# Four chained graph-attention layers on one core: masked scores as two parts, memsets as wait carriers, and another stage order

### What does this kernel compute?

```python
# L0 (alpha 0.1); L2 the same with alpha 0.2 and only the 16 largest weights of a row kept
e = leaky_relu(s1[i] + s2[j], alpha)
e = where(adj == 0, -1e9, e)
h = elu(softmax(e) @ (x @ W))

# L1, three times (alpha 0.2)
e = leaky_relu(si[i] + sj[j] + b, 0.2)
e = where(adj + I > 0, e, -inf)
h = layernorm(x + softmax(e) @ x) * g1 + beta1
x = layernorm(h + gelu(h @ W1 + b1) @ W2 + b2) * g2 + beta2

# L3: 8 heads of 32, masked softmax attention, relu, output projection
```

### Which lines change?

Three things change.

The scores of a masked layer are split in two. With z = s[i] + t[j], leaky(z) = alpha z + (1 - alpha) relu(z); the part alpha s[i] is constant along a row and leaves the softmax unchanged, so it is dropped. The factors are folded into the weights once. VectorE subtracts the mask from the broadcast scores in PSUM (`zs`, `masked_targets`), ScalarE makes the rectified part into the buffer `PT` (`zs`, `rectified_part`), and VectorE adds the two and finds the row's extreme in the same pass (`mx`, `masked_max`), which is directly the exponential's bias except in L2. The first evictions of transposed weights, which also write `PT`, wait for the layer's last maximum.

`hold` gives way to `mark`, a one-element memset per partition, in these stages of VectorE: `mx`, `tk`, `kp`, `sx`, the layer norms and L3's scores. L3's scores have one per four reductions, behind the last of the four matmuls, where there was one `hold` for each.

The stage order is new. The GELU stages of one batch stand in 13 groups with exponentials between them in the list before, and in 11 in the new one.

```diff
     HALF = [
-        ("middle", "L0", "v1"), ("ending", "L1.2", "hT0 ha0 sum1 norm1 f100 f101 hT1"),
-        ("middle", "L0", "bc zs0"), ("ending", "L1.2", "ha1"), ("middle", "L0", "mx0"),
-        ("ending", "L1.2", "f102"), ("middle", "L0", "zs1"), ("ending", "L1.2", "f103"),
-        ("middle", "L0", "exp0 mx1"), ("ending", "L1.2", "f200"), ("middle", "L0", "exp1 pT0 pT1"),
-        ("ending", "L1.2", "f110"), ("middle", "L0", "agg0"), ("ending", "L1.2", "f201 f111"),
+        ("middle", "L0", "v1"), ("ending", "L1.2", "hT0"), ("middle", "L0", "bc"),
+        ("ending", "L1.2", "sum1 norm1 f100 f101 hT1 f102"), ("middle", "L0", "zs0 zs1"),
+        ("ending", "L1.2", "f103 f200"), ("middle", "L0", "exp0 mx0"), ("ending", "L1.2", "f110 f201"),
+        ("middle", "L0", "mx1 pT0 pT1"), ("ending", "L1.2", "f111"), ("middle", "L0", "exp1 agg0"),
+        ("ending", "L1.2", "ha0"), ("middle", "L0", "pT2 pT3"), ("ending", "L1.2", "f202 ha1"),
...
+            def scale_scores(w, key):
+                dve.tensor_scalar(w[:, :, D], w[:, :, D], 1.0 - ALPHA[key], None, ALU.mult).then_inc(folded[key], 1)
+                dve.tensor_scalar(w[:, :, D + 1], w[:, :, D + 1], ALPHA[key], None, ALU.mult).then_inc(folded[key], 1)
...
+            places = itertools.cycle(range(32))
+            def mark():
+                at = next(places)
+                dve.memset(marked[:, at:at + 1], 0.0)
...
-            def leaky_relu(half):
+            def masked_targets(half):
                 def stage(s, it, key):
                     pos = pos1 if key in L1K else pos0
+                    u = Use(s, it, f"bc {key}")
+                    dve.wait_ge(u.filled, u.turn)
                     for t in tiles(half):
-                        dve.wait_ge(summed.sems[s], summed.value(it, key, t))
-                        hold(dve)
+                        last = dve.tensor_tensor(T[s][:, t, :], u.bank[:], pos[s][:, t, :], ALU.subtract)
+                        last.then_inc(masked_out.sems[s], 1)
+                    if half == 1:
+                        dve.wait_ge(masked_out.sems[s], masked_out.value(it, key, NT - 1))
+                        dve.sem_inc(u.evacuated, 1)
+                return stage
+            def masked_max(half):
+                def stage(s, it, key):
+                    for t in tiles(half):
+                        dve.wait_ge(rectified.sems[s], rectified.value(it, key, t))
+                        mark()
+                        there = (T[s][:, t, :], T[s][:, t, :], PT[s][:, t, :])
                         if key == "L2":
-                            dve.tensor_tensor_reduce(T[s][:, t, :], T[s][:, t, :], pos[s][:, t, :], 1.0, LOWEST,
-                                                     ALU.subtract, ALU.max, row_max[s][:, t:t + 1]).then_inc(max_done.sems[s], 1)
+                            dve.tensor_tensor_reduce(*there, 1.0, LOWEST, ALU.add, ALU.max, row_max[s][:, t:t + 1])\
+                                .then_inc(max_done.sems[s], 1)
                         else:
-                            dve.tensor_tensor_reduce(T[s][:, t, :], T[s][:, t, :], pos[s][:, t, :], 1.0, HIGHEST,
-                                                     ALU.add, ALU.min, neg_row[s][:, t:t + 1]).then_inc(max_done.sems[s], 1)
-                    for t in tiles(half):
-                        dve.wait_ge(max_done.sems[s], max_done.value(it, key, t))
-                        if key == "L2":
-                            dve.tensor_scalar(neg_row[s][:, t:t + 1], row_max[s][:, t:t + 1], -1.0, None, ALU.mult)\
-                                .then_inc(neg_row_ready.sems[s], 1)
-                        dve.scalar_tensor_tensor(T[s][:, t, :], T[s][:, t, :], ALPHA[key], T[s][:, t, :], ALU.mult,
-                                                 ALU.max if key == "L2" else ALU.min).then_inc(lrelu_done.sems[s], 1)
-                        if key == "L2":
-                            dve.wait_ge(neg_row_ready.sems[s], neg_row_ready.value(it, key, t))
-                            hold(dve)
-                        dve.scalar_tensor_tensor(neg_max[s][:, t:t + 1], neg_row[s][:, t:t + 1], ALPHA[key],
-                                                 neg_row[s][:, t:t + 1], ALU.mult, ALU.min).then_inc(neg_max_ready.sems[s], 1)
+                            dve.tensor_tensor_reduce(*there, -1.0, HIGHEST, ALU.add, ALU.min, neg_max[s][:, t:t + 1])\
+                                .then_inc(max_done.sems[s], 1)
+                    if key == "L2":
+                        for t in tiles(half):
+                            dve.wait_ge(max_done.sems[s], max_done.value(it, key, t))
+                            dve.tensor_scalar(neg_max[s][:, t:t + 1], row_max[s][:, t:t + 1], -1.0, None, ALU.mult)\
+                                .then_inc(neg_max_ready.sems[s], 1)
...
                     if t % 2:
                         u = Use(s, it, f"pT {key}", t)
+                        if t == 1:
+                            dve.wait_ge(max_done.sems[s], max_done.value(it, key, NT - 1))
                         dve.wait_ge(u.filled, u.turn)
...
                 dve.wait_ge(stats_ready.sems[s], stats_ready.value(it, key, half))
-                hold(dve)
+                mark()
...
+                    if part == 0:
+                        last = HeadUse(s, it, HPC - 1, f"scores {q}")
+                        dve.wait_ge(last.filled, last.filled_at)
+                        mark()
                     for r in range(2 * part, 2 * part + 2):
                         n = HPC * q + r
                         use = HeadUse(s, it, r, f"scores {q}")
-                        dve.wait_ge(use.filled, use.filled_at)
-                        hold(dve)
...
-            def sums(half):
-                def stage(s, it, key):
-                    u = Use(s, it, f"bc {key}")
-                    act.wait_ge(u.filled, u.turn)
+            def rectified_part(half):
+                def stage(s, it, key):
                     for t in tiles(half):
-                        last = act.activation(T[s][:, t, :], u.bank[:], ACT.Identity, bias=target_score(s, key, t),
-                                              scale=1.0 if key == "L2" else -1.0)
-                        last.then_inc(summed.sems[s], 1)
-                    if half == 1:
-                        act.wait_ge(summed.sems[s], summed.value(it, key, NT - 1))
-                        act.sem_inc(u.evacuated, 1)
+                        act.wait_ge(masked_out.sems[s], masked_out.value(it, key, t))
+                        act.activation(PT[s][:, t, :], T[s][:, t, :], ACT.Relu, bias=target_score(s, key, t),
+                                       scale=(1.0 - ALPHA[key]) / ALPHA[key]).then_inc(rectified.sems[s], 1)
```

More of the change, by code:

```diff
@@ L1 @@
 from contextlib import ExitStack
+import itertools
 import concourse.bass as bass
@@ L213, in build @@
         row_max = pair("row_max", [P, NT])
-        neg_row = pair("neg_row", [P, NT])
         neg_max = pair("neg_max", [P, NT])
@@ L312, in place_of @@
             return (r + 1) % HPC if q % 2 == 0 and q else r
-        neg_max_ready = signal("neg_max_ready", [(k, NT) for k in ATT])
-        summed = signal("summed", [(k, NT) for k in ATT])
+        neg_max_ready = signal("neg_max_ready", [("L2", NT)])
+        rectified = signal("rectified", [(k, NT) for k in ATT])
         max_done = signal("max_done", [(k, NT) for k in ATT])
-        neg_row_ready = signal("neg_row_ready", [("L2", NT)])
         edge_step = signal("edge_step", [("L0", 2)])
         topk_step = signal("topk_step", [("L2", 3 * NT)])
-        lrelu_done = signal("lrelu_done", [(k, NT) for k in ATT])
+        masked_out = signal("masked_out", [(k, NT) for k in ATT])
         row_summed = signal("row_summed", [(k, 2 * NT) for k in L1K[1:]])
@@ L340, in build @@
         x1_shifted = signal("x1_shifted", [("L1", 1)])
+        marked = sb("marked", [P, 32], BF16)
         def hold(eng, name="vector"):
@@ L400, in build @@
         N_CONSTS = 8
-        N_FOLDED = {"L0": 2 * DC + 1, "L2": 2 * DC} | {L1K[0]: 4} | {k: 7 for k in L1K[1:]}
+        N_FOLDED = {"L0": 2 * DC + 2, "L2": 2 * DC + 2} | {L1K[0]: 5} | {k: 8 for k in L1K[1:]}
         block = ctx.enter_context(nc.Block())
@@ L602, in wait_weights @@
                     dve.wait_ge(folded[key], 2 * DC)
-                    dve.tensor_scalar(w0_sb[:, :, D], w0_sb[:, :, D], -1.0, None, ALU.mult).then_inc(folded[key], 1)
+                    scale_scores(w0_sb, key)
                 elif key == "L2":
                     fold_sources(wg_sb, [PT2[:, 0, 2 + half, :] for half in range(2)], DC)
+                    dve.wait_ge(folded[key], 2 * DC)
+                    scale_scores(wg_sb, key)
                 else:
@@ L611, in wait_weights @@
                     if l == 0:
-                        dve.tensor_scalar(aw_sb[:, :, 0], aw_sb[:, :, 0], -1.0, None, ALU.mult).then_inc(folded[key], 1)
```

(44 more changed lines are left out.)

### What does the profiler show before the change?

The page is one execution under the profiler, slowest core; times in us unless marked ns, Lnnn a source line. Parts: engine busy times, 40 slices in busy tenths (PEclk is TensorE's granted clock), DMA queues, the critical chain, the costliest instruction groups (busy, mean ns, idle before and its releaser), DMA issues.

```text
span 3773.6 us, 60010 instructions
## 1 busy us (share of the span) xinstructions
PE 3307.7 (88%) x18240; PEld 2566.8 (68%) x18240; DVE 2461.5 (65%) x7151; ACT 2196.3 (58%) x4349; POOL 773.1 (20%) x1052
## 2 busy tenths in 40 slices
PE   6689989898999899989998899889989898999866
PEld 4577766766667677666766677677766766667653
DVE  3466676666757666676666767666676666766654
ACT  2256556665565756656665565756656665565623
POOL 1212122121311222121121211222121121211210
PEclk8899999999999999999999999999999999999989
DMA  5000000000000000000000000000000000000000
GB/s 138 1 1 12 7 12 7 7 7 7 12 7 6 7 7 12 8 12 7 7 7 7 12 7 6 7 7 12 7 12 7 1 12 7 12 7 1 1 6 6
DMA packets 39858, 40.24 MB, mean 11 GB/s; under 512 B 7264, under 2 KB 38240, under 8 KB 39520
## 3 DMA queue, kind: packets, MB, share of 16 engines
q1 hardware_dynamic: 31072, 27.68, 2.5%
q0 software_dynamic: 8448, 8.39, 1.5%
HBM read 36.07 MB, written 8.39 MB: 12 GB/s over the span
## 4 chain that ended last, share of the span: by engine, by line
PE 49%; issue 23%; DVE 12%; ACT 12%; POOL 3%; DVEq 0%; DMA 0%; POOLq 0%; ACTq 0%; SPq 0%
PE acc L1210 11%; PE work L1234 9%; PE acc L1248 7%; PE acc L1314 3%; PE work L1151 3%; ACT PT L1044 3%; PE acc L1283 3%; PE acc L1295 2%; POOL rstd L515 2%; PE work L1122 2%; PE work L1263 2%; PE work L1195 2%; ACT L1044 2%; DVE T L697 2%; PE acc L1343 2%
## 5 line engine op out<-in xcount | busy, mean ns | idle before, releaser
L1234 PE MATMUL work<-XT,w_sb 128*128 128x256 f32 x3072 | 732.7, 384 | 36.6 <-DVE XT L821 15.0
L515 POOL TENSOR_TENSOR rstd<-var_eps,minus_half 128x2 f32<-128x2 f32 x320 | 225.2, 704 | 2601.2 <-DVE var_eps L773 2601.0
L1248 PE MATMUL acc<-w_sb,gT 128*128 128x256 f32 x3072 | 724.7, 383 | 0.0
L1234 PEld LDWEIGHTS work<-XT,w_sb 128*128 128x128 f32 x3072 | 557.7, 190 | 168.0 <-ACT gT L1026 35.4
L1248 PEld LDWEIGHTS acc<-w_sb,gT 128*128 128x128 f32 x3072 | 575.7, 192 | 95.7 <-issue 22.8
L1026 ACT ACTIVATE gT<-work,b_sb 128x256 f32<-128x256 f32 x768 | 342.3, 472 | 209.1 <-PE work L1234 201.6
L1210 PE MATMUL acc<-X,PT 128*128 128x256 f32 x1536 | 378.0, 402 | 24.7 <-ACT PT L994 24.1
L1210 PEld LDWEIGHTS acc<-X,PT 128*128 128x128 f32 x1536 | 305.0, 202 | 98.0 <-issue 31.1
L1026 ACT ACT_TABLE_LOAD x198 | 254.0, 1283 | 3.5
L757 DVE COPY PT<-work 128x512 f32<-128x512 f32 x160 | 109.6, 685 | 222.9 <-PE work L1195 221.2
L764 DVE BATCH_NORM_STATS2 stats<-R 128x6 f32<-128x256 f32 x640 | 240.9, 418 | 11.0
(11 more groups left out here) (155 smaller groups left out, 5955.3 us busy)
## 6 DMA issues: line engine op xcount, KB each, us to landing
HX<-in_x SPq DMA_DIRECT2D x16, 512.0 KB, 3.8
pos<-in_adj POOLq DMA_DIRECT2D x16, 512.0 KB, 5.7
out<-X SPq DMA_DIRECT2D x32, 256.0 KB, 2.1
w_sb<-in_L_gnn_W SPq DMA_DIRECT2D x6, 1024.0 KB, 8.6
g_sb<-in_L_gnn_g SPq DMA_DIRECT2D x6, 128.0 KB, 6.5
awr_sb<-in_L_gnn_attn_w SPq DMA_DIRECT2D x2, 256.0 KB, 7.8
c_sb<-in_L_gnn_beta SPq DMA_DIRECT2D x3, 128.0 KB, 4.3
PT<-in_L_gnn_b SPq DMA_DIRECT2D x3, 128.0 KB, 5.8
```

The costliest lines, as they stand in the source:

```text
L515: pool.tensor_tensor(rstd[s][:, half_rows(half)], var_eps[s][:, half_rows(half)], minus_half[:], ALU.pow)\
L1234: last = pe.matmul(u.bank[:, 0:HN], w1_sb[:, l, c, f * P:(f + 1) * P], XT[s][:, c, half * HN:(half + 1) * HN], start=(c == 0), stop=(c == ...
L1248: last = pe.matmul(acc[s][half][:, i, :], gT[s][:, f, i * P:(i + 1) * P], w2_sb[:, l, f, :], start=(f == 0 and i == 0), stop=(f == FC - 1) ...
```

### What were the times without the change?

| what | value |
|---|---|
| time, median of 3 (lowest to highest) | 3777.41 us (3774.29 to 3780.37) |
| span of the profiled execution | 3773.6 us |
| TensorE matmul busy | 3307.7 us (88%), 18240 instructions |
| VectorE busy | 2461.5 us (65%), 7151 instructions |
| ScalarE busy | 2196.3 us (58%), 4349 instructions |
| GpSimd busy | 773.1 us (20%) |
| chain that ended last | PE 49%, issue 23%, DVE 12%, ACT 12%, POOL 3% |
| mean granted TensorE clock | 0.969 |

### Did it help?

Change in run time: -6.3%.

The changed kernel took 3539.86 us (3537.44 to 3541.92) against 3778.89 us for the kernel before in the same comparison: a ratio of 0.9366, with a 95% interval of 0.9352 to 0.9379. That is 239 us less.

A forecast was written before the change was run, and what follows sets the result against it. The prediction took TensorE's matmuls (3307.7 of 3773.6 us) as the bound, with only 466 us of waits winnable. Terms of 25 us (table switches) and 15 us (chain, norm waits) made 40 us less: 3737 us, range 3665 to 3800 us.

The forecast's parts named there:

- TensorE sets the pace, and only its 466 us of waits can be won: TensorE: unchanged matmuls fill 3307.7 of the 3773.6 us span; only the other 466 us, waits for ScalarE or VectorE, can shrink.
- The order: two table switches fewer per batch, a third of 78 us of ScalarE's time reaching TensorE, 25 us: ScalarE: 11 GELU groups per batch instead of 13 save some 60 table loads, 78 us; perhaps a third reaches TensorE, 25 us.
- The order's placement, together with the shorter chain, 15 us: TensorE's waits for the exponential (56.2 us) and norms (53.0 us): shorter chain and reordered norm waits give another 15 us.
- VectorE's load stays within 65 us less and 92 us more: VectorE: leaky pass (225.2 us) and negated maximum (64.6 us) go; subtraction (225 us) and memsets (at most 157 us) come.
- the bound of 144 ns: VectorE's new memsets: about 1,090, each at most the small negation's 144 ns, cost 157 us as an upper bound.
- 707 was assumed: VectorE's subtraction out of PSUM: 320 tiles at the leaky pass's 707 ns give the 225 us back.
- From VectorE's side, no gain from the memsets: VectorE: memsets replace about 1,540 semaphore instructions not counted as busy; no gain expected from its busy time as such.
- The split scores shorten the chain from three passes to one, but add a crossing to ScalarE: Between rectified part and exponential: two passes fewer, about 0.9 us per tile; a further ScalarE crossing gives part back.
- The way to the other side: memsets and ordering hold back the normalizations, 3810 us: VectorE's normalizations: held back, they become new matmul waits through in-order queues, ending at 3810 us; chance of slower 0.24.

### Why was the prediction right in direction and wrong in size?

The main cause of the 239 us is the new stage order. With the order alone, the kernel took 3620.84 us, 157 us less than before, and with the old order put back into the changed kernel it took 3880.69 us, 103 us more than before. The order gains mainly by where stages stand in the in-order queues, and more of it behind L3's first query stage than ahead of it: with the new order only from that stage on, the kernel took 3666.73 us, 113 us less, and the idle time ahead of five groups of L3's matmuls fell from 146.7 to 56.0 us; with it only up to that stage, 3713.08 us, 67 us less. Which moves of stages within the list count was not tried.

- *TensorE sets the pace, and only its 466 us of waits can be won.* The frame held: the waits fell to 259 us, and 207 us of the span's 234 came from them. The matmuls' own busy time fell by another 26 us, from 3307.7 to 3281.3 us, which the frame had counted as fixed; the mean granted clock was no higher for it (0.969 before, 0.961 after).
- *The order: two table switches fewer per batch, a third of 78 us of ScalarE's time reaching TensorE, 25 us.* This was about right as a term, though its reason, that ScalarE is mostly waiting, was not (it was busy 58% of the span): with the two switches put back under the new order, the kernel took 3640.43 us, 20 us more. The Trainium skill's page "ScalarE: Activation LUTs", in the section "Table sets: the hidden batching unit", advises doing all functions of one set before switching; the trace agrees in that the loads at the GELU line fell from 198 to 168, at 1283 ns each, and the run prices it at 20 us.
- *The order's placement, together with the shorter chain, 15 us.* This is the step that failed. The forecast looked at two waits of TensorE, 56.2 us for the exponential and 53.0 us for normalized rows, and took a little from each. The other 30 groups of waits, of at most 39.1 us each, were left out. Placement alone was worth about 137 us (157 less 20). With only the order changed, the two waits fell to 20.6 and 33.5 us, 55 us together, more than the forecast took. More still came from L3, whose waits the forecast did not speak of: 70.2 us ahead of its score matmuls, 24.7 us ahead of its projection, 20.0, 16.9 and 14.9 us ahead of three more groups. These five had 146.7 us before and 69.2 us with the order alone, 77.5 of the 136 us by which all of TensorE's idle time fell. A new list moves all of them at once, some the other way: the wait for L1's scores grew from 12.6 to 42.7 us.
- *VectorE's load stays within 65 us less and 92 us more.* It did: 2468.1 us against 2461.5 us. The memsets took 59 ns each, well under the bound of 144 ns, and the subtraction 682 ns where 707 was assumed. But the low price did not show as a lower load, since other passes became longer: the normalization into `HX` took 187.3 us in all instead of 118.8 us.
- *From VectorE's side, no gain from the memsets.* Wrong. The semaphore instructions were known not to be counted as busy, and their price was not looked for in the idle column: 0.149 us idle ahead of each normalization's aggregate, 0.043 us with a memset. Memsets alone gained 26 us in the kernel before, 28 us under the new order (3620.84 to 3593.18 us), and 61 us in the changed kernel (3600.91 to 3539.86 us), each time with one wait in place of four ahead of L3's score reductions. About 45 of the 61 us are left between runs of an equal granted clock.
- *The split scores shorten the chain from three passes to one, but add a crossing to ScalarE.* Both were there, and the order decided which one won, but the gain did not come where it was forecast. Under the new order and the memsets the split is worth 53 us (3593.18 to 3539.86 us): ScalarE's exponentials wait 29.1 us for their bias instead of 57.1 us, yet TensorE's wait for the exponentials does not fall (20.1 and 22.5 us). Of TensorE's waits, that for L2's kept weights fell, from 27.2 to 9.4 us, and 30 us of the gain in the traces are matmul busy time. Under the old order the split costs 128 us (3752.41 to 3880.69 us): ScalarE then stands still ahead of each second half, 93.6 us in all, for a subtraction that VectorE does behind the first half's maximum, with GELU work queued behind it.
- *The way to the other side: memsets and ordering hold back the normalizations, 3810 us.* It did not come about as a loss. TensorE's wait for normalized rows at its transposes fell from 53.0 to 31.2 us, though the normalization into `HX` became longer and the wait for L1's scores, made from such rows, grew from 12.6 to 39.7 us.

Added one after another to the kernel before, as order, then scores, then memsets, the parts give 157, 20 and 61 us. The parts are not additive: with the memsets ahead of the scores, they give 157, 28 and 53 us.

### What carries over to other kernels?

In a kernel of in-order queues, price a new stage order by all waits of the engine that sets the pace, summed, and not by the two largest: here TensorE stood 466 us, almost all of it in 32 groups of waits, and a new list alone brought that down to 330 us. A change of dataflow and the order of its stages are one change: with the memsets in both, the split scores gained 53 us with the order made for them and lost 128 us in the old one. An instruction that is not counted as busy can still have a price, and here it was found in the idle time of the instruction behind it.

### What was not expected of the hardware?

A VectorE pass became longer while its form stayed the same. The normalization into `HX` took 413 ns per tile before and 626 ns after (118.8 and 187.3 us in all; 639 ns with the order alone). In the timeline of the kernel after, VectorE first, then GpSimd, start us and us:

```profile
1892.98 0.74 DVE L803 TENSOR_SCALAR HX<-R,mean_var,rstd 128x256 f32<-128x256 f32 x2 [0.80 <-POOL rstd L512]
1900.06 1.53 DVE L803 TENSOR_SCALAR HX<-R,mean_var,rstd 128x256 f32<-128x256 f32 x2 [0.80 <-POOL rstd L512]
```

```profile
1892.26 0.69 POOL L512 TENSOR_TENSOR rstd<-var_eps,minus_half 128x2 f32<-128x2 f32 x1 [5.94 <-DVE var_eps L798]
1899.34 0.69 POOL L512 TENSOR_TENSOR rstd<-var_eps,minus_half 128x2 f32<-128x2 f32 x1 [6.39 <-DVE var_eps L798]
1899.99 1.46 POOL L520 TENSOR_TENSOR R<-HX,g_sb 128x256 f32<-128x256 f32 x2
```

The pair of tiles took 0.74 us while GpSimd stood still, and 1.53 us while GpSimd multiplied two other tiles by the gain. Counted over the whole trace of the kernel after, 146 of the 320 passes overlap such a multiplication or the addition behind it and take 884 ns on average, and the other 174 take 410 ns; in the kernel before, none of the 320 overlaps one. That the two engines get in each other's way is read from these overlaps and was not tried by itself.

A table switch cost its load and little more. Of the kernel before, ScalarE's timeline:

```profile
1856.31 1.26 ACT L972 ACTIVATE T<-work,V 128x512 f32<-128x512 f32 x2
1857.59 1.28 ACT L1026 ACT_TABLE_LOAD   x1
1858.89 0.84 ACT L1026 ACTIVATE gT<-work,b_sb 128x256 f32<-128x256 f32 x2
```

From the end of one activation (1857.57) to the start of the next (1858.89) it is 1.32 us; the median over this trace's 396 loads is 1.31 us. The Trainium skill's page "ScalarE: Activation LUTs", in the section "What ACT_TABLE_LOAD costs", counts 1283 ns for the load, which the trace shows, and a drain of about 1380 ns more, which these switches do not show; the measurement decides here.

Finally, a wait with a semaphore instruction of its own between two VectorE passes left 0.149 us and one with a memset 0.043 us. The Trainium skill's page "VectorE: DVE Perf Modes", in the section "The DRAIN you can't avoid", found that a semaphore after each of eight copies costs nothing extra. That is another arrangement; here the wait comes with an instruction of its own, and replacing some 1,500 of these by memsets, fewer of them in L3, gained 26 to 61 us.
